# Storing the dense rows' first layer, and another spread of dense tiles over the steps of the last stage

## The chip, the cores and the metric

The kernel runs on one core of a Trainium2 chip. The metric is the time of one execution on the device in microseconds (us). The kernel before took 2900.63 us (median of 3 runs, 2894.53 to 2905.24). A core has TensorE (PE, with the weight loads shown apart as PEld), VectorE (DVE), ScalarE (ACT), GpSimd (POOL), SyncE (SP), and 16 DMA engines that all of them feed. Everything is in float32, and each float32 matmul shows as two in the trace.

## What is computed

A graph network over 100,000 nodes with 64 features and 25,000 edges (src, dst), sorted by dst. Cut to what matters here:

```python
# L0: three SAGE layers; agg(h) = mean over a node's incoming edges of h[src]
h0 = relu(batchnorm(agg(x) @ Wl0.T + x @ Wr0.T + b0))          # 64 -> 128
h1 = relu(batchnorm(agg(h0) @ Wl1.T + h0 @ Wr1.T + b1)) + h0   # 128 -> 128
u  = agg(h1) @ Wl2.T + h1 @ Wr2.T + b2                         # 128 -> 64
x  = layernorm(x + u)
# L1: one weight matrix per edge type (32), messages summed per target, mean
out = mean over incoming edges of x[src] @ rel_weight[type]
x  = layernorm(x + out + x @ self_weight + bias)
```

The batch norms take their means and variances over all nodes, so a layer must be finished for all rows before the next one's scale and shift are known.

## The kernel before

Nodes that are the target of an edge are few (at most 25,000). The kernel treats the rows in two ways. *Dense* rows are all 100,000 nodes, computed as if they had no incoming edge: 196 tiles of 512 rows (the last has 160), held transposed, features on the 128 partitions. *Edge* rows (one per edge, 49 groups of 512) carry the aggregates and overwrite the targets' rows in the output at the end.

The stages follow one another: ordering and layout (to about 70 us); "sums" (to 636), which reads x, takes the first aggregates and moments, and stores every dense tile of x, transposed, as `xT_dense`; "layer1" (about 640 to 1166); "bn1" (to 1455), the statistics of the second batch norm; "layer2" (to 1875), the edge rows of layers 2 and 3; and "tail" (from 1884), the last stage, with all dense rows and the relations.

*Layer 1.* Per dense tile: SP loads `xT` (128 KB; eight slots), PE forms the first layer with `W0_top` and `W0_bot` (256 columns each) in `pH0`, ACT takes relu into `h0d` (128 x 512, four slots), PE multiplies by `Wr1T`, VectorE takes the statistics. `h0d` is then overwritten. Between the tiles, one group of edge rows for four dense tiles. All loads and stores of this stage go through SP, in the order in which `group(g)` of its block lists them.

*The tail.* `DenseRows` computes a dense tile anew from `xT`: `first` (the two halves of W0), `relu0` on ACT, `second` (512 columns, bank `pH1`), `residual` on VectorE (maximum and addition of h0), `third` (into `pU`: U_x on `xT`, U_h on `h2`), then a first layer norm (`squares`, `root` on ACT, `first_norm` on VectorE), a second one, and the store to `out`. `shift_rows` on VectorE adds a constant to `xT` ahead of it. The program writes the work of each engine in steps G = 0 to 112, each engine's `for G in range(STEPS)`. Step G handles two dense tiles, 2G and 2G+1 (the function `tiles`), so dense tiles last from step 0 to 97. Beside them, steps 0 to 59 carry the relations (57 groups: POOL gathers 4 x 128 rows of aggregates, layer norm, transpose, product with the relation's weights, store of the messages), and steps 62 to 110 the sums (49 groups: POOL gathers 4 x 128 messages, PE sums them by target, layer norm, POOL scatters 4 x 128 finished rows into `out`). POOL does all relation gathers, then waits for the last stored message, then all message gathers, then all scatters; a scatter waits for its normalised group (`f_o`) and for the stores of the dense tiles that it overwrites (`dense.progress`).

What holds an engine back is the order of its own list, and semaphores: `u_done` (third is done), `y_done`, `h2_ready`, `loaded` and so on. Rings give the distance that one engine may run ahead of another: 8 slots of `xT`, 4 of `h0` and of `pU`, 2 of `h2`, 4 of the relations' rows.

## Time and profile before

| | us |
|---|---|
| median of 3 runs | 2900.63 |
| the profiled execution, its own time | 2900.67 |
| its span | 2899.0 |
| PE busy | 2632.8 (91%) |
| DVE busy | 1868.1 (64%) |
| POOL busy | 1712.8 (59%) |
| ACT busy | 1472.4 (51%) |

The span is from the first to the last instruction that was recorded. "Busy" is the time in which an engine had an instruction of the program under way; matmul ends are modelled, so a busy PE is not PE at its peak. PEclk is the share of full clock (2.4 GHz) that was granted to PE: 1.00 in nearly all of the span, 0.50 in its last 129 us. A row of the timeline merges instructions of one line that follow one another: its start, the time that they take, how many they are, and in brackets how long the engine was idle ahead of it and what ended that. The order of an engine's list is printed by a program, with no times in it; the digits of ring slots are left out of names there (`h_dense` is `h0_dense`, `tail_dH` is `pH0` or `pH1`).

### The profile page before, as it was taken

How to read it: one execution, taken by the hardware profiler on the slowest of the kernel's cores; microseconds unless marked ns; L12 is line 12 of the kernel's file. 1: busy time of each engine (PE TensorE's matmuls, PEld its weight loads, DVE VectorE, ACT ScalarE, POOL GpSimd, SP SyncE). 2: the span in 40 equal slices, each digit the busy share in tenths (PEclk: the TensorE clock that was granted, in tenths of full speed). 3: DMA queues.
4: the chain of work that ended last, by engine and by line, in shares of the span. 5: the costliest groups of instructions: out<-in, count | busy, mean ns of one | idle time of the engine just before them, and what ended most of it. 6: DMA issues, size and time to landing. Idle time of an engine off the chain costs nothing. (4 is left out here: it accounts for less than half of the span.)

```text
span 2899.0 us, 58588 instructions
## 1 busy us (share of the span) xinstructions
PE 2632.8 (91%) x15525; PEld 2074.4 (72%) x15525; DVE 1868.1 (64%) x6542; ACT 1472.4 (51%) x5646; POOL 1712.8 (59%) x1824
## 2 busy tenths in 40 slices
PE   2898999879999999899969999899999999999991
PEld 0786878766777777444458888777777788888891
DVE  2556556654555555233368888778888878888870
ACT  0111112115555555444424444479999997777730
POOL 0777757744333332677657777554444427777776
PEclk9999999989999999999989999999999999999955
DMA  4675758654545544578757777544444454443330
GB/s 152 182 220 150 220 151 217 185 168 143 148 151 148 152 149 140 171 211 234 226 184 231 231 229 232 156 114 116 116 114 116 113 97 113 120 120 109 100 96 21
DMA packets 488097, 452.58 MB, mean 156 GB/s; under 512 B 167578, under 2 KB 381561, under 8 KB 486931
## 3 DMA queue, kind: packets, MB, share of 16 engines
q1 hardware_dynamic: 316593, 287.04, 33.1%
q10 hardware_dynamic: 116448, 101.58, 11.4%
q0 software_dynamic: 54848, 61.56, 10.0%
q8 instruction: 85, 1.39, 0.2%
q14 instruction: 123, 1.01, 0.1%
HBM read 287.20 MB, written 163.96 MB: 156 GB/s over the span
## 5 line engine op out<-in xcount | busy, mean ns | idle before, releaser
L2368 POOL DMA_INDIRECT tail_A<-agg,tail_ue x228 | 220.0, 965 | 250.6 <-DMA tail_ue<-u_by_rel 178.9
L1349 POOL DMA_INDIRECT layer_Z<-agg,layer_idx x196 | 187.6, 957 | 302.1 <-DMA layer_Z<-x_src 253.4
L875 ACT ACTIVATE sums_xT<-sums_pRel,b_pair 128x256 f32<-128x256 f32 x196 | 92.8, 474 | 476.8 <-PE sums_pRel L939 464.9
L1469 DVE BATCH_NORM_STATS2 statD<-layer_pH 128x512 f32 (+1 forms) x196 | 136.7, 697 | 238.7 <-PE layer_pH L1371 238.7
L1781 PEld LDWEIGHTS tail_pU<-U_h,tail_dh 128*128 128x128 f32 x1568 | 236.3, 191 | 20.5
L858 POOL DMA_INDIRECT sums_Z<-in_x,sums_dst_i x196 | 201.1, 1026 | 81.4 <-issue 61.5
L2380 POOL DMA_INDIRECT tail_M<-msg_by_rel,rel_pos x196 | 187.5, 956 | 96.9 <-issue 55.9
L2025 POOL DMA_INDIRECT u_by_rel<-layer_ue,rel_pos x196 | 197.4, 1007 | 69.7 <-issue 62.1
L1781 PE MATMUL tail_pU<-U_h,tail_dh 128*128 128x128 f32 x1568 | 238.1, 274 | 0.0
L846 POOL DMA_INDIRECT sums_xs<-in_x,sums_src_i x196 | 199.2, 1016 | 60.1 <-issue 60.1
L2392 POOL DMA_INDIRECT out<-tail_M,out_idx x196 | 197.6, 1008 | 62.4 <-issue 61.2
L1777 PE MATMUL tail_pU<-U_x,tail_xT 128*128 128x256 f32 (+1 forms) x784 | 233.7, 380 | 0.0
L1767 PE MATMUL tail_dH<-tail_dh,tail_Wr1s 128*128 128x512 f32 x392 | 211.4, 621 | 3.0 <-DVE tail_dh L1863 1.8
L1371 PE MATMUL layer_pH<-layer_h0d,Wr1T 128*128 128x512 f32 x392 | 199.8, 591 | 0.9 <-DVE statD L1469 0.9
L1812 ACT ACTIVATE tail_dh<-tail_dH,tail_shift,bn 128x512 f32<-128x512 f32 x196 | 153.2, 782 | 76.7 <-PE tail_dH L1760 76.7
L1818 ACT ACTIVATE tail_sq<-tail_y 128x64 f32<-128x64 f32 (+1 forms) x784 | 189.9, 254 | 0.0
L1873 DVE SCALAR_TENSOR_TENSOR tail_y<-tail_pU,tail_small,biasC_row 128x64 f32<-128x64 f32 (+1 forms) x784 | 168.4, 278 | 6.9
L1818 ACT ACTIVATE tail_sq<-tail_pU 128x64 f32<-128x64 f32 (+1 forms) x784 | 161.5, 218 | 9.0 <-issue 5.8
L1639 DVE COPY bn_h<-bn_pH 128x512 f32<-128x512 f32 x49 | 33.9, 692 | 198.2 <-PE bn_pH L1591 198.2
L1818 ACT ACTIVATION_READ_ACCUMULATOR tail_sq<-tail_y 128x1 f32 (+1 forms) x784 | 156.8, 200 | 0.0
L1818 ACT ACTIVATION_READ_ACCUMULATOR tail_sq<-tail_pU 128x1 f32 (+1 forms) x784 | 156.6, 203 | 0.0
L219 ACT ACTIVATE layer_agg_out<-layer_run_kept,weight_col 128x128 f32<-128x128 f32 x196 | 78.9, 403 | 152.3 <-DVE layer_run_kept L214 150.1
(377 smaller groups left out, 7251.6 us busy)
## 6 DMA issues: line engine op xcount, KB each, us to landing
layer_run_dst_tile<-dst_flat SPq DMA_DIRECT2D x98, 256.0 KB
h_dst<-bn_h SPq DMA_DIRECT2D x98, 256.0 KB
sums_xd<-in_x SPq DMA_DIRECT2D x195, 128.0 KB
xT_dense<-sums_xT ACTq DMA_DIRECT2D x195, 128.0 KB
layer_xT<-xT_dense SPq DMA_DIRECT2D x195, 128.0 KB
out<-tail_o SPq DMA_DIRECT2D x195, 128.0 KB
tail_xT<-xT_dense ACTq DMA_DIRECT2D x187, 128.0 KB
sums_run_dst_tile<-dst_flat SPq DMA_DIRECT2D x49, 256.0 KB
```

The costliest lines, as they stand in the source:

```text
L846: eng.indirect_dma_start(xs[:, slot, j, 0:IN], None, x, bass.IndirectOffsetOnAxis(ap=src_i[:, t:t + 1], axis=0))\
L858: eng.indirect_dma_start(Z[:, slot, j, 0:IN], None, x, bass.IndirectOffsetOnAxis(ap=dst_i[:, t:t + 1], axis=0))\
L1349: eng.indirect_dma_start(Z[:, slot, j, IN:P], None, agg0, bass.IndirectOffsetOnAxis(ap=idx[:, slot, j:j + 1], axis=0))\
L1371: eng.matmul(pH1[:, 0:w], Wr1T[:], h0d[:, slot % 4, 0:w], start=True, stop=True).then_inc(d_h1, 1)
L1767: eng.matmul(self.pH1[:, 0:w], self.Wr1s[:], self.h0[:, slot % 4, 0:w], start=True, stop=True)\
L1777: eng.matmul(bank[:, h * 256:(h + 1) * 256], self.xT[:, slot, h * p:(h + 1) * p], U_x[:], start=True, stop=False)
L1781: ins = eng.matmul(bank[:, q * P:(q + 1) * P], self.h2[:, slot % 2, (2 * k + h) * p:(2 * k + h + 1) * p], U_h[:], start=False, stop=k == 1)
L1818: ins = eng.activation(junk[0:p, slot % 2, q, :], rows[:, q, :], ACT.Square, accum_out=sums[0:p, slot % 4, q:q + 1])
L2025: eng.indirect_dma_start(u_by_rel, bass.IndirectOffsetOnAxis(ap=rel_pos[:, t:t + 1], axis=0), ue[:, slot, j, :], None).then_inc(scattered[ ...
L2368: eng.indirect_dma_start(A[:, slot, j, :], None, agg2, bass.IndirectOffsetOnAxis(ap=ue[:, slot, j, OUT:].bitcast(I32), axis=0))\
L2380: eng.indirect_dma_start(M[:, t, :], None, msg_by_rel, bass.IndirectOffsetOnAxis(ap=rel_pos[:, t:t + 1], axis=0))\
L2392: eng.indirect_dma_start(out, bass.IndirectOffsetOnAxis(ap=out_idx[:, t:t + 1], axis=0), M[:, t, :], None, bounds_check=N_NODES - 1, oob_i ...
```

## The change

Layer 1 stores each `h0d` tile to a new array `h0_dense` in HBM (196 x 256 KB). ACT's relu waits until the store of the tile that had its slot is done. In the tail `first` and `relu0` are gone, with the small product and the two vector operations that prepared their shift: `h0` is loaded from `h0_dense` by ACT's DMA queue, behind the load of `xT`, three tiles ahead. `pH1` has two banks (the one of `pH0` is free), `h2` four slots, and `second` and `residual` run two tiles ahead of `third` instead of one.

The dense tiles are spread otherwise over the steps: one per step up to G = 59, then three per step (so they last to G = 105). Of three tiles, one comes ahead of the sums and two behind. The relations' `turn_rows` is ahead of the step's dense tile on PE.

```diff
+    h0_dense = scratch("h0_dense", [D_GROUPS + 1, P, GROUP])
 # layer 1, SP
+                def store_dense(d, slot):
+                    w = 4 * rows_of(d)
+                    eng.wait_ge(d_relu, d + 3)
+                    eng.dma_start(at(h0_dense, d)[:, 0:w], h0d[:, slot, 0:w]).then_inc(h0d_stored[slot], 16)
...
                             load_dense(g * J + j + DRING, (slot * J + j) % DRING)
+                        store_dense(g * J + j, j)
 # layer 1, ACT
-                def relu_dense(d, slot):
+                def relu_dense(d, slot, turn):
                     w = 4 * rows_of(d)
                     eng.wait_ge(d_h0, d + 1)
+                    eng.wait_ge(h0d_stored[slot % 4], 16 * (2 * turn + slot // 4) + 16)
 # tail, DenseRows
-                self.h2 = sb("dh2", [P, 2, GROUP])
+                self.h2 = sb("dh2", [P, 4, GROUP])
-                self.pH0 = psum("dH0")
+                self.h0_loaded = ring("d_h0_loaded", 4)
-                self.pH1 = psum("dH1")
+                self.pH1 = psum("dH1", 2)
+            def load_h0(self, eng, d, slot):
+                w = 4 * self.rows_of(d)
+                eng.dma_start(self.h0[:, slot % 4, 0:w], at(h0_dense, d)[:, 0:w]).then_inc(self.h0_loaded[slot % 4], 16)
-            def first(self, eng, d, slot):
...
-            def second(self, eng, d, slot):
+            def second(self, eng, d, slot, turn):
                 w = 4 * self.rows_of(d)
-                eng.wait_ge(self.h0_ready, d + 3)
-                eng.wait_ge(self.h2_ready, d + 2)
+                eng.wait_ge(self.h0_loaded[slot % 4], 16 * (turn * (self.SLOTS // 4) + slot // 4) + 16)
+                eng.wait_ge(self.h2_ready, d + 1)
...
             def tensor(self, eng, d, slot):
-                if self.exists(d + 1):
-                    self.second(eng, d + 1, slot + 1)
                 if self.exists(d + 2):
-                    self.first(eng, d + 2, (slot + 2) % self.SLOTS)
+                    self.second(eng, d + 2, *later(slot, d // self.SLOTS, 2, self.SLOTS))
                 self.third(eng, d, slot)
-            def relu0(self, eng, d, slot):
...
             def scalar(self, eng, d, slot):
                 if self.exists(d - 1):
...
                     eng.wait_ge(self.u_done, d)
                     if self.exists(d - 1 + self.SLOTS):
                         self.load(eng, d - 1 + self.SLOTS, (slot - 1) % self.SLOTS)
+                    if self.exists(d + 3):
+                        self.load_h0(eng, d + 3, slot + 3)
...
-                if self.exists(d + 2):
-                    self.relu0(eng, d + 2, slot + 2)
...
             def vector(self, eng, d, slot, turn):
-                if self.exists(d + 1):
-                    self.residual(eng, d + 1, slot + 1)
+                if self.exists(d + 2):
+                    self.residual(eng, d + 2, slot + 2)
 # tail, the steps
+            EARLY = FIRST_SUM - 2
+            def first_tile(G):
+                return G if G < EARLY else EARLY + 3 * (G - EARLY)
             def tiles(G, ahead):
-                return [d if d < dense.n + ahead else None for d in (2 * G, 2 * G + 1)]
+                return [d for d in range(first_tile(G), first_tile(G + 1)) if d < dense.n + ahead]
 # tail, PE (ACT and VectorE likewise)
                 for G in range(STEPS):
-                    for n, d in enumerate(tiles(G, 0)):
-                        if d is not None:
-                            dense.tensor(eng, d, d % dense.SLOTS)
-                        if n == 0 and in_rel(G - 2):
-                            turn_rows(G - 2)
-                        if n == 1 and in_rel(G - 2):
-                            products(G - 2)
-                        if n == 0 and in_sum(G - FIRST_SUM):
-                            sums(G - FIRST_SUM)
+                    if in_rel(G - 2):
+                        turn_rows(G - 2)
+                    for d in tiles(G, 0)[:1]:
+                        dense.tensor(eng, d, d % dense.SLOTS)
+                    if in_sum(G - FIRST_SUM):
+                        sums(G - FIRST_SUM)
+                    for d in tiles(G, 0)[1:]:
+                        dense.tensor(eng, d, d % dense.SLOTS)
+                    if in_rel(G - 2):
+                        products(G - 2)
```

On PE, one step of the sums part before: the sums of a group (L277, L284), then two tiles, each `second` (L1767), `first` of a later tile (L1759, L1760) and `third` (L1777, L1781).

```order
L277 MATMUL tail_pR<-tail_M,tail_run_R 128x64 x10
L284 MATMUL tail_pR<-tail_run_kept,tail_run_Q 128x64 x4
L1767 MATMUL tail_dH<-tail_dh,tail_Wr1s 128x512
L1759 MATMUL tail_dH<-tail_xT,W_top 128x256
L1760 MATMUL tail_dH<-tail_xT,W_bot 128x256
L1777 MATMUL tail_pU<-U_x,tail_xT 128x256
L1781 MATMUL tail_pU<-U_h,tail_dh 128x128 x2
```

And the start of the same step now; `second` is L1776 and `third` L1787 and L1791.

```order
L277 MATMUL tail_pR<-tail_M,tail_run_R 128x64 x10
L284 MATMUL tail_pR<-tail_run_kept,tail_run_Q 128x64 x4
L1776 MATMUL tail_dH<-tail_dh,tail_Wr1s 128x512
L1787 MATMUL tail_pU<-U_x,tail_xT 128x256
L1791 MATMUL tail_pU<-U_h,tail_dh 128x128 x2
L1787 MATMUL tail_pU<-U_x,tail_xT 128x256
L1791 MATMUL tail_pU<-U_h,tail_dh 128x128 x2
L1776 MATMUL tail_dH<-tail_dh,tail_Wr1s 128x512
```

The two halves of W0 are gone, and three `second` and `third` pairs stand in a step instead of two.

On ACT, two tiles of the sums part before, from the load of `xT`; L1818 are the squares, L1826 the roots, L1812 the relu.

```order
L1742 DMA tail_xT<-xT_dense 128x256
L1818 ACTIVATE tail_sq,tail_small<-tail_pU 128x64 x4
L1812 ACTIVATE tail_dh<-tail_dH,tail_shift,bn 128x512
L1826 ACTIVATE tail_small<-tail_small,eps_col 128x4
L1818 ACTIVATE tail_sq,tail_small<-tail_y 128x64 x4
L1826 ACTIVATE tail_small<-tail_small,eps_col 128x4
```

The same tile now; L1758 is the load of h0.

```order
L1754 DMA tail_xT<-xT_dense 128x256
L1758 DMA tail_dh<-h_dense 128x512
L1817 ACTIVATE tail_sq,tail_small<-tail_pU 128x64 x4
L1825 ACTIVATE tail_small<-tail_small,eps_col 128x4
L1817 ACTIVATE tail_sq,tail_small<-tail_y 128x64 x4
L1825 ACTIVATE tail_small<-tail_small,eps_col 128x4
```

The relu has gone from between the squares and the root, and a second load stands behind the first, both behind ACT's wait for `third` of the tile before.

On SP in layer 1, from a group's last store to the next group's; before, four loads of `xT` stood together here.

```order
L1306 DMA h_src<-layer_h0e 128x512
...
L1302 DMA layer_xT<-xT_dense 128x256
...
L1311 DMA h_dense<-layer_h0d 128x512
...
L1302 DMA layer_xT<-xT_dense 128x256
...
L1311 DMA h_dense<-layer_h0d 128x512
...
L1302 DMA layer_xT<-xT_dense 128x256
...
L1311 DMA h_dense<-layer_h0d 128x512
```

Behind each load a store of 256 KB now waits for its relu.

## Rows read from the trace of the kernel before

**Rows 1.** Busy time by stage: stretch, length; last three: PEclk, DMA share, GB/s

```profile
700.00:1100.00 400.00, 400.00 (x1917) 284.39 (x1916) 208.65 (x420) 225.63 (x385) 154.13 (x193) 1.00 0.51 152
1340.00:1440.00 100.00, 92.05 (x311) 46.02 (x310) 33.05 (x53) 44.13 (x68) 75.68 (x80) 1.00 0.81 233
1920.00:2340.00 420.00, 418.51 (x2375) 332.05 (x2374) 354.88 (x1604) 399.90 (x2273) 196.94 (x204) 1.00 0.44 114
2420.00:2720.00 300.00, 300.00 (x1905) 259.07 (x1904) 262.28 (x1099) 225.34 (x1280) 228.24 (x236) 1.00 0.42 115
```

**Rows 2.** The relation gathers' line: ns min/median/max, first and last start

```profile
L2368 POOL DMA_INDIRECT tail_A<-agg,tail_ue x228: 942/947/1185, 1887.6 to 2344.3; - x114
```

**Rows 3.** Timeline, relation part, SP and POOL: start, us taken, what

```profile
2120.94 0.43 SPq L2326 DMA_DIRECT2D tail_ue<-u_by_rel  x1
...
2124.10 0.95 POOL L2368 DMA_INDIRECT tail_A<-agg,tail_ue  x1 [2.65 <-DMA tail_ue<-u_by_rel]
2125.35 1.09 POOL L2368 DMA_INDIRECT tail_A<-agg,tail_ue  x1 [0.30 <-issue]
```

**Rows 4.** The chain of waits, relation part: start, us, what

```profile
1928.02 1.06 PE tail_dH L1767 x2
...
2285.32 1.05 PE tail_dH L1767 x2
```

**Rows 5.** Timeline, the end, of PE, ACT and POOL

```profile
2823.18 4.47 PE L277 MATMUL tail_pR<-tail_M,tail_run_R 128*128 128x64 f32 x20
...
2829.16 4.47 PE L277 MATMUL tail_pR<-tail_M,tail_run_R 128*128 128x64 f32 x20
...
2838.70 1.43 ACT L2449 ACTIVATE tail_M<-tail_ye,tail_std 128x64 f32<-128x64 f32 x4 [0.44 <-DVE tail_std L2507]
...
2887.32 0.98 POOL L2392 DMA_INDIRECT out<-tail_M,out_idx  x1 [0.30 <-issue]
2888.61 0.98 POOL L2392 DMA_INDIRECT out<-tail_M,out_idx  x1 [0.30 <-issue]
```

**Rows 6.** Layer 1's second product: ns min/median/max, first and last start

```profile
L1371 PE MATMUL layer_pH<-layer_h0d,Wr1T x392: 299/592/668, 658.2 to 1165.2; 128*128 128x512 f32 x195, 128*128 128x160 f32 x1
```

**Rows 7.** Timeline of PE, a step of the sums part

```profile
2600.96 2.34 PE L277 MATMUL tail_pR<-tail_M,tail_run_R 128*128 128x64 f32 x20
...
2604.04 1.08 PE L1767 MATMUL tail_dH<-tail_dh,tail_Wr1s 128*128 128x512 f32 x2
2604.95 0.59 PE L1759 MATMUL tail_dH<-tail_xT,W_top 128*128 128x256 f32 x2
...
2605.81 0.59 PE L1777 MATMUL tail_pU<-U_x,tail_xT 128*128 128x256 f32 x2
...
2611.05 2.34 PE L277 MATMUL tail_pR<-tail_M,tail_run_R 128*128 128x64 f32 x20
```

**Rows 8.** Timeline of DVE, a step of the relation part

```profile
2124.57 0.17 DVE L2505 RECIPROCAL tail_std<-tail_std 128x4 f32<-128x4 f32 x1
...
2126.18 0.74 DVE L1863 SCALAR_TENSOR_TENSOR tail_dh<-tail_dH,tail_shift,tail_dh 128x512 f32<-128x512 f32 x1
...
2128.76 0.37 DVE L2496 BATCH_NORM_AGGREGATE tail_mv<-tail_stats 128x2 f32<-128x6 f32 x4
...
2129.24 0.75 DVE L1863 SCALAR_TENSOR_TENSOR tail_dh<-tail_dH,tail_shift,tail_dh 128x512 f32<-128x512 f32 x1
```

**Rows 9.** Timeline of ACT, a relu of the tail

```profile
2606.02 0.78 ACT L1812 ACTIVATE tail_dh<-tail_dH,tail_shift,bn 128x512 f32<-128x512 f32 x1 [0.97 <-PE tail_dH L1760]
```

**Rows 10.** Timeline of DVE, its wait in a step of the sums part

```profile
2607.01 0.18 DVE L1870 RECIPROCAL tail_small<-tail_small 128x4 f32<-128x4 f32 x1 [0.47 <-ACT tail_small L1826]
```

**Rows 11.** Busy time in stretches of 3 us; PE first, PEclk third from the end

```profile
1428.00:1431.00 3.00, 1.75 (x6) 0.45 (x4) 1.10 (x2) 1.55 (x2) 2.39 (x3) 1.00 0.97 270
...
2757.00:2760.00 3.00, 1.71 (x16) 1.57 (x15) 2.66 (x13) 2.11 (x18) 2.39 (x3) 1.00 0.45 146
2760.00:2763.00 3.00, 2.39 (x12) 2.42 (x12) 2.75 (x11) 2.94 (x16) 2.39 (x3) 0.52 0.08 25
```

More of the change, by code:

```diff
@@ L1333, in _ @@
                     group(g, g % 2, g // 2)
+                for slot in range(4):
+                    eng.wait_ge(h0d_stored[slot], 16 * E_GROUPS + 16)
                 for slot in range(2):
@@ L1425, in _ @@
                     eng.sem_inc(h0_stored[slot], 16)
-                def relu_dense(d, slot):
+                for slot in range(4):
+                    eng.sem_inc(h0d_stored[slot], 16)
+                def relu_dense(d, slot, turn):
                     w = 4 * rows_of(d)
                     eng.wait_ge(d_h0, d + 1)
+                    eng.wait_ge(h0d_stored[slot % 4], 16 * (2 * turn + slot // 4) + 16)
                     eng.activation(h0d[:, slot % 4, 0:w], pH0[:, slot % 2, 0:w], ACT.Relu, bias=SH0D, scale=SC0).then_inc(d_relu, 1)
@@ L1447, in group @@
                         if not isinstance(d, int) or d + 2 <= D_GROUPS:
-                            relu_dense(d + 2, slot * J + j + 2)
+                            relu_dense(d + 2, slot * J + j + 2, turn)
                         if more and j == 0:
@@ L1717, in __init__ @@
                 self.sum1, self.std1, self.r1, self.sum2, self.std2, self.r2 = (small[:, i] for i in range(6))
[L1718 removed]
+                self.h0_loaded = ring("d_h0_loaded", 4)
                 self.BUF = 4
[L1720 removed]
+                self.pH1 = psum("dH1", 2)
                 self.pU = psum("pU", 4)
                 self.loaded, self.stored = ring("d_loaded", self.SLOTS), ring("d_stored", 4)
[L1723 to L1724 removed]
+                self.shifted, self.second_done, self.h2_ready = (sem(f"d_{n}") for n in ("shifted", "second", "h2"))
                 self.u_done, self.y_done, self.o_done = (sem(f"d_{n}") for n in ("u", "y", "o"))
@@ L1772, in third @@
                 p = self.rows_of(d)
+                eng.wait_ge(self.shifted, d + 1)
                 eng.wait_ge(self.y_done, d + 1)
@@ L1792, in start_tensor @@
                     .then_inc(self.s_rows, 1)
-                eng.wait_ge(self.s_ready, 2)
-                eng.matmul(self.pU[:, 2, 0:1], W0_top[:], self.shift[:, 0:1], start=True, stop=True).then_inc(self.s_rows, 1)
-                eng.wait_ge(self.s_ready, 6)
-                self.first(eng, 0, 0)
-                self.first(eng, 1, 1)
-                self.second(eng, 0, 0)
+                eng.wait_ge(self.s_ready, 3)
+                self.second(eng, 0, 0, 0)
+                self.second(eng, 1, 1, 0)
             def tensor(self, eng, d, slot):
-                if self.exists(d + 1):
-                    self.second(eng, d + 1, slot + 1)
                 if self.exists(d + 2):
-                    self.first(eng, d + 2, (slot + 2) % self.SLOTS)
+                    self.second(eng, d + 2, *later(slot, d // self.SLOTS, 2, self.SLOTS))
                 self.third(eng, d, slot)
-            def relu0(self, eng, d, slot):
-                w = 4 * self.rows_of(d)
-                eng.wait_ge(self.first_done, d + 1)
-                eng.activation(self.h0[:, slot % 4, 0:w], self.pH0[:, 0:w], ACT.Relu, bias=self.shift[:, 1:2], scale=SC0)\
-                    .then_inc(self.h0_ready, 1)
             def squares(self, eng, d, slot, norm, rows, junk, sums):
@@ L2340, in _ @@
                     for d in tiles(G, 4):
-                        if d is not None and dense.exists(d - 4):
+                        if dense.exists(d - 4):
                             dense.store(eng, d - 4, d % 4)
@@ L2548, in _ @@
                         runs.select(eng, g + 1, (g + 1) % 2, (g + 1) // 2)
-                    for n, d in enumerate(tiles(G, 3)):
-                        if d is not None:
-                            dense.vector(eng, d, d % dense.SLOTS, d // dense.SLOTS)
-                        if n == 0:
-                            if in_rel(G):
-                                aggregate(0, G)
-                            if in_sum(g):
-                                second_sum(g)
-                        if n == 1 and in_sum(g):
-                            aggregate(1, g)
-                    if G == (dense.n + 3) // 2:
+                    for d in tiles(G, 3)[:1]:
+                        dense.vector(eng, d, d % dense.SLOTS, d // dense.SLOTS)
+                    if in_rel(G):
+                        aggregate(0, G)
+                    if in_sum(g):
+                        second_sum(g)
+                    for d in tiles(G, 3)[1:]:
+                        dense.vector(eng, d, d % dense.SLOTS, d // dense.SLOTS)
+                    if in_sum(g):
+                        aggregate(1, g)
+                    if dense.n + 2 in tiles(G, 3):
                         dense.finish_vector(eng)
```

70 lines of the change are left out of this document (28 added, 42 removed).

## The prediction

> **What bounds the kernel now.** The page's busy shares are means over stages with different limits, so I read it first and then the busy times by stage, the gathers of POOL, the chain of waits, and one step of the last stage on each engine. By stage [rows 1] the reader is to see where PE is the limit: in layer 1 (700 to 1100 us) PE is busy all the time and the DMA engines 0.51 of it, at 152 GB/s; in the last stage's relation part (1920 to 2340) PE 418.5 of 420 us with ACT right behind, 399.9; in its sums part (2420 to 2720) PE 300.0 of 300. So a matmul taken from the last stage is time, as long as nothing else is near. POOL is the one to check. Its first gather of the last stage starts at 1887.6 [rows 2], and it has three lots of work in turn: 228 gathers for the relations, 196 gathers of messages, 196 scatters to the output. In the relation part it waits [rows 3]: a gather starts 2.65 us late, released by the load of tail_ue. So there POOL is slowed by the pace of the steps. One relation step lasts 8.12 us: the chain's matmul L1767 stands at 1928.02 and 44 steps later at 2285.32 [rows 4]. After 2380 POOL never rests, and it ends the kernel: the last result to scatter is ready at 2840.1, the last scatter starts 49 us later, at 2888.61 [rows 5]. The kernel before therefore has two limits of almost the same length behind 2380, PE's work up to 2840 and POOL's up to 2889, and both start only when the relation part is over.
>
> **The sum.** All times of one profiled execution: span 2899.0, its own time 2900.7, which is the median of the runs shown (2900.63).
>
> *Layer 1.* Added: 196 stores of 256 KB (one is shorter), all on SP's queue, behind each tile's load [the order of SP in front]. No matmul or activation changes. A tile's L1371 comes every (1165.2 - 658.2)/195 = 2.6 us [rows 6], a group of four tiles lasts 10.4 us and moves 152 GB/s x 10.4 = 1.58 MB; with 1.05 MB more it needs 253 GB/s. At the rate the DMA engines reach while busy, 152/0.51 = 298 GB/s, their share rises to about 0.85. The nearest row is the stage at 1340 to 1440: 0.81 busy at 233 GB/s, with PE 92% busy [rows 1]. PE does not wait for stores, except through ACT: h0d has four slots, and ACT now waits for the store of tile d-4. The store for the first tile of a group is issued last among agg, the dst rows and h0_src, some 900 KB, about 3 us at 298 GB/s, plus its own 0.9 and a landing of 2: 6 to 7 us after the group's last scale, and ACT wants the slot 3 tiles = 7.8 us after it. It just fits. Bounds: 0; and 2.63 MB at 233 GB/s = 11.3 us a group, 49 x 0.9 = +44. I take +5, near the lower end, since neither the share nor the slot is quite used up.
>
> *Start of the last stage.* One small product, two vector steps and two first tiles go, 3 to 4 us; the same cold start is left. From the first gather to the pace I count 8 us.
>
> *Relation part, now one dense tile a step.* Cost of a dense tile on PE: (2611.05 - 2604.04)/2 = 3.51 us, of which W_top and W_bot take 2604.95 to 2605.81, 0.86 [rows 7]; 2.65 is left. PE: 8.12 - 3.51 - 0.86 = 3.75 us a step. VectorE: the relation's own work is 2124.57 to 2126.18, 1.61, a tile 2126.18 to 2128.76, 2.58, and the aggregate 0.48 up to 2129.24 [rows 8]: 4.67. ScalarE: 399.9/420 x 8.12 = 7.73 with two tiles; without two relus of 0.78 [rows 9] and the relation's 2.0 (the normalisation L2449 is 1.43 of it, as in [rows 5]) a tile is 2.1, so 4.1, with 0.4 for the second DMA issue 4.5. POOL: four gathers at 1.25 [rows 3], 5.0, and with the slower ones (1.39 apart) 5.15. POOL becomes the longest, and nothing of it is hidden. I take 5.6, not 5.15: PE would idle a third of each step, and its clock may fall now and then (below). 57 steps x 5.6 = 319. Ends: 5.15, and PE's 3.75 at half clock, 7.2 (L277 takes 4.47 us there [rows 5] and 2.34 at full [rows 7]): 294 to 410. Behind it three steps with a tile alone, 3 x 4.8 = 14, then two with three tiles, 20.
>
> *Sums part, now three tiles a step.* VectorE: a step takes 10.09 us with two tiles (2600.96 to 2611.05, [rows 7]), less a wait of 0.47 for ACT [rows 10] that a third tile fills, plus 2.58: 12.2. PE: 3.08 for the sums (2600.96 to 2604.04) and 3 x 2.65 = 11.0. So VectorE takes PE's place as the bound. Is h0 there in time? The load for tile d+3 is issued by ACT when third(d-1) is done, and second(d+3) stands only two places later on PE. Where the sums lie between, 5.7 us pass; where only second and third lie between, 2.65. The trigger to the first use of a load is 3.16 us in the row pair SP 2120.94 and POOL 2124.10 [rows 3], for 130 KB; behind the load of xT and twice the size I count 0.8 more, 4.0 at most. PE's own cycle through that wait is then 4.0 + 2.65 + 3.08 + 2.65 = 12.4 (load; second and third; sums; second and third). The two are equal within what I can read; I take 12.4. Ends: 12.1 (VectorE without any wait) and 14.4 (load 6 us). (196 - 66)/3 = 43.3 steps x 12.4 = 537; ends 524 and 624.
>
> *End.* Dense tiles end at step 105, sums at 110. The sums alone run at 2829.16 - 2823.18 = 5.98 us a group [rows 5], since PE's clock falls once the tiles are gone [rows 11]: 5 x 6.2 = 31; from the last sums to the last normalised row 5; four scatters 5; from the last scatter to the end of the span 9.4. POOL is no limit any more: its gathers start at about 2240, are done 196 x 1.25 = 245 us later, and the scatters, 1.29 us each [rows 5], catch up with the results (5.2 us a group against 12.4) before 2700. 31 + 5 + 5 + 10 = 51.
>
> Together 1887.6 + 8 + 319 + 14 + 20 + 537 + 51 = 2837; + 5 = 2842; + 1.7 outside the span = 2844.
>
> **A rule against the change.** PE's clock: with 1.71 us of work in the three us from 2757 it stood at 0.52 (1.2 GHz) in the next three, while with 1.75 us in the three from 1428 it stayed at 2.4 GHz [rows 11]. A relation step with 3.75 us of work in 5.6 lies close to that. The Trainium skill, "TensorE: Matmul & The Clock Gate", section "HAM oscillation — how this bites in real kernels", says that a loop whose matmuls are short against the waits between them falls back to the slow clock at each turn. By that rule each of the 57 steps would run at half clock, 7.2 us, and the sum would be 2935; by the row at 1428 it would be 2819.
>
> **Rivals.**
> 1. *Forecast*, 2844, own range 2805 to 2885: POOL about sets the relation part, VectorE and the h0 wait share the sums part. Chance 0.56.
> 2. *Nothing is lost at the seams*: 5.15 and 12.1 a step. 2844 - 26 - 13 = 2805. For it: POOL's back-to-back pitch is steady. Against: engines that are all within 1 us of each other rarely add up without waits. 0.11.
> 3. *The h0 load decides the sums part* (the slower side). second(d+3) on PE waits at the two tiles that stand together; with 6 us from trigger to use the cycle is 14.4 us, 43.3 x 2.0 = +87: 2931. It decides against the change from 57/43.3 = 1.3 us more a step, a load of 5.3 us. For it: ACT issues it only after its own queue, xT goes first, and three times 512 KB a step cross the DMA engines. Against: they are 0.42 busy there now [rows 1], and go to about 0.65. 0.14.
> 4. *Layer 1 becomes bound by the DMA engines*: +44, 2883; the gain is half eaten. For it: 253 GB/s is more than any stage here shows. Against: at 233 GB/s there is still PE 92% busy. 0.10.
> 5. *PE's clock stays low in the relation part*, as above: 57 x 1.6 = +91, 2935. For it: PE's third of idle time. Against: at half clock PE has no idle time left, and it was idle time that stood ahead of the fall [rows 11]. 0.09.
> That the change would not do what it says has no room: the stores, loads and removed products all stand in the order.
>
> **The numbers.** No change that a measurement can tell is within 0.5%, 2886 to 2915. Faster: nearly all of 1 and 2, half of 4 and a little of 5, 0.72. Same: the upper edge of 1, the rest of 4, the lower edges of 3 and 5, 0.12. Slower: 0.16. The range reaches from a little under case 2 into case 3: 2792 to 2935.
>
> **What would show it.** Relation steps 5.2 to 6 us apart with POOL gathers nearly back to back; sums steps 12.1 to 13 us with VectorE over 90% busy; PE idle before L1776 at one tile in three, for a us or two, released by a DMA; layer 1 as long as before, DMA share about 0.85; POOL waiting for ACT at the end. It is wrong if a sums step takes over 13.7 us, a relation step over 6.6, or if layer 1 grows by more than 20 us.

## The result, and the profile after

The changed kernel takes **2877.6 us** (median of 5 runs, 2876.2 to 2879.3) against 2900.6 (2894.5 to 2908.2) of the kernel before on the same chip: ratio **0.9917, 95% interval 0.9898 to 0.9936**. That is 0.8% faster, 23 us where 57 were forecast: the direction was right, the size was not. From the page, the totals (busy us, share of the span, instructions):

```profile
span 2875.9 us, 57628 instructions
PE 2497.9 (87%) x14739; PEld 1932.4 (67%) x14739; DVE 1870.8 (65%) x6540; ACT 1365.6 (47%) x5450; POOL 1706.9 (59%) x1824
```

By stage (the stretch, its length, the busy us and instructions of PE, PEld, VectorE, ScalarE and POOL, then PE's granted clock, the share of the DMA engines and GB/s):

```profile
700.00:1100.00 400.00, 400.00 (x1920) 284.78 (x1919) 209.20 (x424) 224.56 (x383) 152.04 (x190) 1.00 0.78 252
1900.00:2200.00 300.00, 216.69 (x1207) 163.21 (x1206) 229.98 (x1107) 217.47 (x1223) 193.29 (x204) 0.88 0.57 156
2290.00:2790.00 500.00, 444.92 (x2727) 364.77 (x2725) 435.00 (x1791) 344.40 (x2297) 312.04 (x319) 1.00 0.60 173
```

The first window is layer 1: PE is busy without a gap, as in [rows 1], although the DMA engines now move 252 GB/s instead of 152. The two others are the relation part and the sums part of the last stage. In neither is any engine busy all the time: PE has 72% and 89%, VectorE 77% and 87%, POOL 64% and 62%. Where no engine is full, the time is in the waits between them, so they come next (engine and line, releaser: us in total, times, longest us; three rows of 1900 to 2200, four of 2290 to 2790).

```profile
PE tail_pR L2401 <- DVE tail_msg L2520: 81.8, 50, 2.1
POOL tail_A L2366 <- ACT tail_x L2448: 51.8, 42, 2.3
DVE tail_dh L1859 <- PE tail_dH L1776: 39.6, 50, 1.6
...
PE tail_dH L1776 <- DMA tail_dh<-h_dense: 51.5, 66, 2.6
DVE tail_run_R L262 <- DMA tail_run_dst_tile<-dst_flat: 22.7, 37, 1.7
DVE tail_o L1883 <- DVE tail_small L1877: 20.9, 117, 0.5
PE tail_dH L1776 <- DVE tail_dh L1859: 2.0, 3, 0.7
```

The first three name a loop. PE's transposes (L2401), which the change puts at the head of a step, wait for VectorE's copy of the messages (L2520), as they write into the bank `tail_pR` that it reads; second (L1776) stands behind them; VectorE's residual (L1859) waits for second, and behind it on VectorE stand the rest of the dense tile, the factors and the next copy of the messages. One turn of it, in rows of the timeline (start, duration, operation, and in brackets the idle time before it and what ended it; VectorE, then PE, then POOL):

```profile
2064.97 0.42 DVE L2520 COPY tail_msg<-tail_pR 128x256 f32<-128x256 f32 x1
2066.97 0.75 DVE L1859 SCALAR_TENSOR_TENSOR tail_dh<-tail_dH,tail_shift,tail_dh 128x512 f32<-128x512 f32 x1 [0.60 <-PE tail_dH L1776]
2070.87 0.42 DVE L2520 COPY tail_msg<-tail_pR 128x256 f32<-128x256 f32 x1
...
2065.54 0.41 PE L2401 MATMUL tail_pR<-ident,tail_x 128*128 128x128 f32 x2 [2.00 <-DVE tail_msg L2520]
2065.79 1.14 PE L1776 MATMUL tail_dH<-tail_dh,tail_Wr1s 128*128 128x512 f32 x2
2066.73 1.06 PE L1787 MATMUL tail_pU<-U_x,tail_xT 128*128 128x256 f32 x2
...
2064.75 0.94 POOL L2366 DMA_INDIRECT tail_A<-agg,tail_ue  x1 [1.88 <-ACT tail_x L2448]
```

From copy to residual 2.0 us, from residual to the next copy 3.9. The 56 pitches of L2520 (from one start to the next) between 1905.04 and 2238.94 have a mean of 5.96 us and a median of 5.71; the most frequent are 5.61 and 5.62. In 24 of them the granted clock is 0.71 to 0.80, that is, it stood at 1.2 GHz for a part of the turn, as in the one above, where L1787 takes 1.06 us instead of 0.60. Eight of the 24 are 5.9 to 6.1 us long, fourteen 6.2 to 7.1, and two near the end 7.5 and 8.5. Of the other 32, two at the end are 4.5 us and the rest 5.5 to 5.8. In the chain of waits of 2290 to 2790 the load of the targets has the largest share, 31.5%. On SP and VectorE that looks so (SPq is a DMA issue of SP; three rows of SP, then two of VectorE):

```profile
2498.33 11.20 SPq L1769 DMA_DIRECT2D out<-tail_o  x3
2509.58 0.43 SPq L250 DMA_DIRECT2D tail_run_dst_tile<-dst_flat  x1
2510.06 0.45 SPq L2327 DMA_DIRECT2D tail_ye<-y_dst  x1
...
2511.34 0.42 DVE L1883 TENSOR_TENSOR tail_o<-tail_y,tail_small 128x256 f32<-128x256 f32 x1 [0.17 <-DVE tail_small L1877]
2513.18 1.43 DVE L262 TENSOR_SCALAR tail_run_R<-tail_run_dst_tile,dst_col 128x512 f32<-128x512 int32 x4 [0.28 <-DMA tail_run_dst_tile<-dst_flat]
```

SP's queue is in order, and a step's load of the targets (L250) stands behind the step's three stores of finished rows (L1769), each of which waits for VectorE. So the load goes out at 2509.58 and VectorE wants it 3.3 us later; it lands too late by the 0.28 us in brackets, and in 37 steps by 22.7 us together. In the kernel before, with two stores ahead of it, the same load goes out 5.4 us before its use in most steps, and VectorE doesn't wait for it. A sums step takes (2797.84 - 2270.73)/41 = 12.86 us (first and 42nd start of the means, L297).

**Where the missing gain is.** From POOL's first gather to the first sums the forecast had 361 us, the trace has 1881.29 to 2267.32, 386: +25. From there to the end of the span it had 588, the trace 609: +20. Against that the profiled execution reached the last stage 6 us earlier than that of before, and the 5 us for layer 1 were not needed: 2844 + 45 - 6 - 5 = 2878. The 6 us are chance: in the runs below that have the same layer 1 the first gather starts anywhere from 1880.2 to 1893.0.

### The profile page after: what moved, and what is told of

Read it like the earlier page. It is cut to its first block and busy times, and to the rows that moved or that the text cites. A ratio compares the mean times of both kernels' runs of the same rounds, so it can differ in the third digit from the quotient of the medians.

```text
span 2875.9 us, 57628 instructions
## 1 busy us (share of the span) xinstructions
PE 2497.9 (87%) x14739; PEld 1932.4 (67%) x14739; DVE 1870.8 (65%) x6540; ACT 1365.6 (47%) x5450; POOL 1706.9 (59%) x1824
## 5 line engine op out<-in xcount | busy, mean ns | idle before, releaser
L1776 PE MATMUL tail_dH<-tail_dh,tail_Wr1s 128*128 128x512 f32 x392 | 228.0, 665 | 69.1 <-DMA tail_dh<-h_dense 62.0
L1791 PEld LDWEIGHTS tail_pU<-U_h,tail_dh 128*128 128x128 f32 x1568 | 251.6, 202 | 25.4
L1787 PE MATMUL tail_pU<-U_x,tail_xT 128*128 128x256 f32 (+1 forms) x784 | 251.2, 404 | 0.0
L1791 PE MATMUL tail_pU<-U_h,tail_dh 128*128 128x128 f32 x1568 | 250.0, 284 | 0.0
L1787 PEld LDWEIGHTS tail_pU<-U_x,tail_xT 128*128 128x128 f32 (+1 forms) x784 | 143.2, 204 | 102.3 <-issue 96.4
L1859 DVE SCALAR_TENSOR_TENSOR tail_dh<-tail_dH,tail_shift,tail_dh 128x512 f32<-128x512 f32 x196 | 145.2, 741 | 53.7 <-PE tail_dH L1776 53.7
L1443 ACT ACTIVATE layer_h0d<-layer_pH,bn 128x512 f32<-128x512 f32 x196 | 150.3, 768 | 8.1
```

The lines of the kernel that those rows point to most:

```text
L1776: eng.matmul(self.pH1[:, slot % 2, 0:w], self.Wr1s[:], self.h0[:, slot % 4, 0:w], start=True, stop=True)\
L1787: eng.matmul(bank[:, h * 256:(h + 1) * 256], self.xT[:, slot, h * p:(h + 1) * p], U_x[:], start=True, stop=False)
L1791: ins = eng.matmul(bank[:, q * P:(q + 1) * P], self.h2[:, slot % 4, (2 * k + h) * p:(2 * k + h + 1) * p], U_h[:], start=False, stop=k == 1)
L1859: eng.scalar_tensor_tensor(self.h2[:, slot % 4, 0:w], self.pH1[:, slot % 2, 0:w], self.shift[:, 2:3], self.h0[:, slot % 4, 0:w], ALU.max, ...
```

## The experiments

All times are medians, each timed in five rounds with the kernel before beside it; ratios are to that kernel. Theory A says that the missing gain is in orders and queues (the loop, SP's queue, the reach of the h0 loads), the rivals that it is in the engines' work, in layer 1 or in PE's clock.

**1. SP's loads ahead of its stores.**
```diff
                     g = G - FIRST_SUM
-                    for d in tiles(G, 4):
-                        if dense.exists(d - 4):
-                            dense.store(eng, d - 4, d % 4)
                     if G > 0 and in_rel(G + 3):
...
                         if g + 2 >= 2:
                             load_y(g + 2)
+                    for d in tiles(G, 4):
+                        if dense.exists(d - 4):
+                            dense.store(eng, d - 4, d % 4)
```


> The changed kernel with one thing turned round on SP in the last stage: a step's loads of ue, ye and the targets (and the store of msg) are issued ahead of the stores of the finished dense rows, not behind them. Theory A (a queue): in the sums part VectorE waits 24.7 us in all, 39 times, for the load of the targets, which SP issues only behind three stores that wait for VectorE's own results; with the load first this wait goes, and the sums step of 12.85 us becomes 12.3: 2877 - 22 = 2855, at the least 2867 if PE's wait for h0 takes half of it over. Theory B (the work itself is longer than I read, or the DMA engines are loaded): the wait moves to the next operation, within 4 us of 2877.

2854.6 us, 0.9857 (0.9836 to 0.9878): 23 us less than the changed kernel. The load that VectorE uses at 2515.48 now goes out a whole step earlier, 15.4 us ahead (the one that SP issues at 2512.18 is for the step after), and L262 no longer waits:

```profile
2500.12 0.43 SPq L250 DMA_DIRECT2D tail_run_dst_tile<-dst_flat  x1
...
2515.48 1.43 DVE L262 TENSOR_SCALAR tail_run_R<-tail_run_dst_tile,dst_col 128x512 f32<-128x512 int32 x4
```

The saving is what the waits of VectorE added up to. A sums step is 12.33 us in the mean, so without this wait the forecast's 12.4 holds. PE's waits for h0 halve by themselves (27.0 us of 51.5); that PE was in part only ahead of a VectorE that was late is a reading of it, not tested.

**2. Eight slots for h0.**
```diff
-                self.h0 = sb("dh0", [P, 4, GROUP])
+                self.h0 = sb("dh0", [P, 8, GROUP])
...
-                    if self.exists(d + 3):
-                        self.load_h0(eng, d + 3, slot + 3)
+                    if self.exists(d + 7):
+                        self.load_h0(eng, d + 7, slot + 7)
```


> The changed kernel with eight slots for the stored first layer in the last stage instead of four, each load issued four tiles earlier. Theory A (latency): PE waits 54.5 us in all, 68 times, for these loads; now each has four more tiles, some 16 us, to land, so PE's waits for h0 go to nearly nothing; VectorE still waits for the targets, so of the 12.85 us a step some 0.3 goes: 2877 - 13 = 2864. Theory B (PE only waits there because it is ahead of VectorE, which sets the pace): PE's waits move to another line (y or the residual) and the time stays within 4 us of 2877. Theory C (bandwidth, not latency): PE still waits for h0, since the same bytes come at the same rate.

2871.9 us, 0.9907 (0.9892 to 0.9922): 6 us less, which is hardly clear of the noise, as the intervals of the two ratios overlap; between the two theories and nearer to B. The sums step is 12.86 us as before, so eight slots alone give nothing there; what the trace shows shorter lies ahead of it, from the first gather to the first sums (376 us instead of 386). In the sums part PE no longer waits for a load; it waits for VectorE instead, whose wait for the targets is as long as ever:

```profile
PE tail_dH L1776 <- DVE tail_dh L1859: 58.7, 55, 1.6
DVE tail_run_R L262 <- DMA tail_run_dst_tile<-dst_flat: 24.4, 37, 1.8
```

**3. Both.**
```diff
+                self.h0 = sb("dh0", [P, 8, GROUP])
...
                             load_y(g + 2)
+                    for d in tiles(G, 4):
...
```


> The two edits together: loads ahead of stores on SP, and eight slots for h0. Theory A: both waits are gone, the sums part goes at the pace of the work alone, VectorE 11.2 us and PE 11.4 us busy of a step: 11.8 to 12.2 a step, 43 x 0.85 = -37: 2840. If only one of the two waits mattered, the same as the better of the two single edits. Theory B: within 4 us of 2877.

2840.4 us, 0.9805 (0.9791 to 0.9819): 37 us less, more than the 23 and 6 of the single edits together. In the sums step alone: 12.86 with neither edit, 12.86 with eight slots, 12.33 with the loads first, 12.15 with both. It is 12.0 us in two of three cases and 12.15 in the mean (2267.12 to 2765.35 for 41), which is the forecast's VectorE bound of 12.1. With VectorE's own wait gone, the h0 loads are next; with both gone VectorE sets the pace.

**4. The transposes behind the dense tile.**
```diff
-                    if in_rel(G - 2):
-                        turn_rows(G - 2)
                     for d in tiles(G, 0)[:1]:
                         dense.tensor(eng, d, d % dense.SLOTS)
+                    if in_rel(G - 2):
+                        turn_rows(G - 2)
```


> The changed kernel with PE's transposes of the relation rows moved back behind the step's dense tile. Theory A (a loop between PE and VectorE): in the relation part PE begins a step with the transposes, which wait for VectorE's copy of the messages (81.8 us in 300); second of the dense tile stands behind them, and VectorE's residual waits for it (39.6 us), with the rest of VectorE's step and the next copy behind: 5.8 us a step. With the transposes behind the tile, second no longer waits for the copy, the loop is cut, and a step goes down to POOL's 5.15 to 5.3: 57 x 0.55 = -31: 2846. Rival (the pace is ScalarE's or POOL's, or PE's clock, which falls 24 times in the relation part): the step stays at 5.8, within 5 us of 2877, or is longer by the wait of the products for ScalarE's copy, which now has no tile to hide behind: 57 x 0.5 = +28: 2905.

2842.2 us, 0.9807 (0.9787 to 0.9827): 35 us less. A relation step's median falls from 5.71 to 5.04 us, about four of POOL's gathers at 1.25, its mean from 5.96 to 5.40. From the first gather to the first sums it is 352 us instead of 386, and behind that 609 as in the changed kernel, so the gain is in the relation part alone. The loop is cut; the products now wait for ScalarE's copy (row of waits, 1900 to 2200), but that wait is inside a step that POOL sets:

```profile
PE tail_pR L2410 <- ACT tail_x1T L2439: 64.0, 54, 2.3
```

**5. The stores of layer 1 alone, in the kernel before.** The edit is the layer 1 half of the change; the last stage is untouched.
```diff
+                        store_dense(g * J + j, j)
...
+                    eng.wait_ge(h0d_stored[slot % 4], 16 * (2 * turn + slot // 4) + 16)
```

> The kernel before with layer 1 of the changed kernel alone: the 196 stores of the dense rows' first layer, which nothing reads; the last stage is as before. Theory A (the stores are hidden): the trace of the changed kernel has PE busy 400 of 400 us in layer 1 with the DMA engines at 0.78, so within 4 us of before, 2899. Rival (part of the missing gain went here, by a slower layer 1 or a later start of what follows): before + 10 to + 25.

2898.5 us against 2898.7, 0.9996 (0.9987 to 1.0005). Some 50 MB of stores cost nothing that can be measured.

**6. The new spread and order alone, in the kernel before.**
```diff
-                return [d if d < dense.n + ahead else None for d in (2 * G, 2 * G + 1)]
+                return [d for d in range(first_tile(G), first_tile(G + 1)) if d < dense.n + ahead]
...
+                    if in_rel(G - 2):
+                        turn_rows(G - 2)
+                    for d in tiles(G, 0)[:1]:
+                        dense.tensor(eng, d, d % dense.SLOTS)
...
```


> The kernel before with the new order of the last stage alone: one dense tile a relation step with the transposes in front, then three tiles a step; the first layer is still computed there. Theory A: relation step 5.8 to 6.2 (the same loop between PE and VectorE, with 0.86 more on PE inside it), 57 x 6.0 = 342; sums part bound by PE, 3.08 + 3 x 3.51 = 13.6, with the wait for the targets hidden beside it, 43.3 x 13.8 = 598; with start 8, three and two steps 34 and end 51 the tail is 1033 against 1011 before: 2898 + 20 = 2918. So the spread by itself gives nothing and costs something, and the removed products carry the gain. Rival (the spread is worth a gain of its own, as POOL's work starts earlier): 2880 or less.

2998.8 us, **1.0354** (1.0336 to 1.0372). The sums part is as expected, 13.59 us a step in the mean; the relation step is 7.39 where 6.0 was expected. Rows of PE, then of ScalarE, then of VectorE, in one step:

```profile
2101.10 0.41 PE L2408 MATMUL tail_pR<-ident,tail_x 128*128 128x128 f32 x2 [1.60 <-DVE tail_msg L2527]
2101.34 1.02 PE L1767 MATMUL tail_dH<-tail_dh,tail_Wr1s 128*128 128x512 f32 x2
2102.64 0.59 PE L1760 MATMUL tail_dH<-tail_xT,W_bot 128*128 128x256 f32 x2
2105.84 0.66 PE L2417 MATMUL tail_pR<-rel_W,tail_x1T 64*128 64x64 f32 x8 [0.85 <-ACT tail_x1T L2446]
...
2103.27 0.78 ACT L1812 ACTIVATE tail_dh<-tail_dH,tail_shift,bn 128x512 f32<-128x512 f32 x1 [2.15 <-PE tail_dH L1760]
2105.42 0.36 ACT L2446 ACTIVATE tail_x1T<-tail_pR 128x256 f32<-128x256 f32 x1
...
2104.26 0.18 DVE L1870 RECIPROCAL tail_small<-tail_small 128x4 f32<-128x4 f32 x1 [1.11 <-ACT tail_small L1826]
2107.24 0.18 DVE L2510 RECIPROCAL tail_std<-tail_std 128x4 f32<-128x4 f32 x1 [0.46 <-ACT tail_std L2450]
```

The loop is there too, and longer: ScalarE's relu (L1812) waits 2.15 us for the tile's last product of the first layer, which stands behind transposes and second; behind that relu stand root (L1826, for which VectorE waits 1.11 us), the squares, ScalarE's copy, the normalisation and the root of the factors (L2450), for which VectorE waits 0.46 us just before its next copy of the messages. The products wait for ScalarE's copy too, but they are done a microsecond before that. At the upper clock this loop is 7.0 us (most pitches). The 18 turns of 7.8 to 8.7 us are those in which the granted clock is 0.78 to 0.80; from 1940 to 2280 it is 0.92 in the mean.

**7. The loads with the old spread and order** (two tiles a step, the transposes between them).
```diff
-                return [d for d in range(first_tile(G), first_tile(G + 1)) if d < dense.n + ahead]
+                return [d if d < dense.n + ahead else None for d in (2 * G, 2 * G + 1)]
...
+                        if n == 0 and in_rel(G - 2):
+                            turn_rows(G - 2)
...
```

> The changed kernel with the old spread and the old order in the steps: two dense tiles in every step, the transposes between them; the first layer is stored and loaded as in the change. Theory A: relation step by VectorE, 1.61 + 2 x 2.58 + 0.48 = 7.25, with some waits 7.6, 57 x 7.6 = 433; POOL's 196 message gathers begin then at about 2335 and with the scatters take 196 x 2.54 = 498 us without rest: 2833, and the end 12: 2845, POOL being the limit and PE's gain of the sums part lost beside it. That is better than the changed kernel by 30: the new spread would then cost more than it gives. Rival (the new spread is what makes the loads pay): 2877 or more.

2868.5 us, 0.9903 (0.9888 to 0.9918): 9 us better than the changed kernel, not 30, and the intervals of the two ratios overlap. POOL works from 2344.69 to 2851.17 without rest, so what counts is when the relation part ends. Its step is 7.54 us, about the 7.6 that was expected, so the step isn't what the expectation missed: the message gathers start at 2344.69 where 2335 was put, from there to the end of the span it is 517 us where 510 were, and the median is 5 us above the traced execution. The 7.54 is longer than VectorE's work of 7.25. In the chain of waits of 1950 to 2250 the loads of h0 have the largest share, 20.8%. Four of its pieces, start and duration:

```profile
1961.59 4.72 DMA tail_dh<-h_dense
1996.54 1.05 PE tail_dH L1776 x2
2003.81 3.83 DMA tail_dh<-h_dense
2029.21 5.26 DMA tail_dh<-h_dense
```

**8. A filler for PE's clock.** Two products more in each relation step of the changed kernel, ahead of the transposes.
```diff
...
+                for _ in range(2):
+                    eng.matmul(self.pH1[:, slot % 2, :], self.Wr1s[:], self.h0[:, slot % 4, :], start=True, stop=True)
...
                     if in_rel(G - 2):
+                        dense.filler(eng, G + 2, *later(G % dense.SLOTS, G // dense.SLOTS, 2, dense.SLOTS))
                         turn_rows(G - 2)
```


> The changed kernel with two more products of 128x512 in each relation step, at the place where PE waits for VectorE's copy of the messages (the operands of second for the step's tile, into the bank that second overwrites; nothing reads them): 1.2 us of PE work a step in a wait of 1.6. Theory A (PE's falls of clock cost next to nothing there, the loop's waits do): within 6 us of 2877, later rather than earlier, since now and then the filler reaches over the wait. Rival (the 24 falls of the clock in the relation part are what stretches the step from 5.15 to 5.8): the clock stays at its upper level, the step shortens to 5.3, 2877 - 28 = 2849.

2864.6 us, 0.9881 (0.9866 to 0.9896): 13 us less, with 1.98 us more of PE in every step. Both expectations missed; the truth is between. The window of 1900 to 2200:

```profile
1900.00:2200.00 300.00, 292.60 (x1479) 185.01 (x1478) 240.84 (x1162) 226.79 (x1276) 202.94 (x216) 1.00 0.60 161
```

The granted clock is 1.00 in this window (0.88 in the changed kernel), and the pitch is 5.62 us in the median and 5.74 in the mean, after 5.71 and 5.96. Of the long ones of 6.2 us and more two are left, both at a granted clock of 1.00, and one of 11.4 us at 2203.5, in which PE waits 4.3 us for a load of h0. So the loop is 5.6 us at 2.4 GHz. In the changed kernel the fourteen turns of 6.2 to 7.1 us are 14 us longer together than fourteen of 5.6, and the eight of 5.9 to 6.1 another 3: the falls cost some 17 us, the two turns near the end not counted, and the filler gives 13 back.

**9. All three edits together** (the diffs of 1, 2 and 4).

> The three edits that gained, together: loads ahead of the stores on SP, eight slots for h0, and the transposes behind the dense tile. They act in different parts of the last stage, the first two in the sums part (-37), the third in the relation part (-35), so theory A has them add up: 2877 - 72 = 2805. Rival (a shorter relation part only moves the wait, since POOL's gathers of messages or ScalarE come next): 2820 to 2840.

2804.1 us, 0.9675 (0.9661 to 0.9689): 74 us less than the changed kernel, about the sum of 37 and 35. They act in different parts and add up.

**10. The same, with the transposes between second and third.**
```diff
                     self.second(eng, d + 2, *later(slot, d // self.SLOTS, 2, self.SLOTS))
+                between()
                 self.third(eng, d, slot)
...
-                        dense.tensor(eng, d, d % dense.SLOTS)
-                    if in_rel(G - 2):
-                        turn_rows(G - 2)
+                        dense.tensor(eng, d, d % dense.SLOTS, lambda: turn_rows(G - 2) if in_rel(G - 2) else None)
```


> As the kernel with all three edits, but the transposes stand between second and third of the dense tile. Theory A: what matters is only that second doesn't wait for VectorE's copy of the messages; here it doesn't, and in addition ScalarE's copy of the transposed rows (64 us of PE's waits in 280 with the transposes behind) hides behind third, so PE's waits shrink while the step stays at POOL's 5.1 to 5.2: 2800 to 2806, the same within the measurement or a little less. Rival (third must not wait for VectorE's copy either): the step returns to 5.8: 2840.

**2795.5 us, 0.9654** (0.9641 to 0.9667), the lowest of all: 102 us less than the kernel before. Its interval overlaps with that of experiment 9, so that it is the better of the two is not shown by the times alone. Two rows of waits of 1900 to 2200, the windows of both parts, and two rows of POOL:

```profile
PE tail_pR L2402 <- DVE tail_msg L2519: 40.4, 52, 2.3
PE tail_pR L2411 <- ACT tail_x1T L2438: 30.9, 52, 3.6
...
1900.00:2180.00 280.00, 213.32 (x1296) 150.65 (x1295) 240.97 (x1187) 229.84 (x1297) 205.82 (x216) 0.98 0.67 174
2280.00:2740.00 460.00, 423.39 (x2656) 351.96 (x2655) 419.82 (x1746) 335.65 (x2242) 296.19 (x302) 1.00 0.61 177
...
2062.29 0.95 POOL L2367 DMA_INDIRECT tail_A<-agg,tail_ue  x1 [0.30 <-issue]
2063.54 0.95 POOL L2367 DMA_INDIRECT tail_A<-agg,tail_ue  x1 [0.30 <-issue]
```

PE's wait for ScalarE's copy is half of that in experiment 4, the granted clock is 0.98, and the mean step is 5.19 us where experiment 9 has 5.30. POOL gathers every 1.25 us: the forecast's lower end of 5.15 a step holds once the loop is gone.

**11. Two tiles a step, eight slots.** The spread of experiment 7 with the edit of experiment 2.

> The changed kernel with the old spread (two dense tiles in every step) and now eight slots for h0. With four slots this came out at 2868 where 2845 was expected; its chain of waits in the relation part is 21% loads of h0, and POOL works without rest from the last relation step to its last scatter. Theory A: the loads were what stretched its relation step from 7.25 to 7.54; with eight slots it is 7.3, POOL begins the message gathers 14 us earlier, and the end comes 14 us earlier: 2854, still bound by POOL. Rival (ScalarE's and VectorE's work as such is 7.5 a step): 2868.

2844.9 us, 0.9824 (0.981 to 0.9837): 24 us less than with four slots. The direction is theory A's, the size larger: the relation step is 7.27 (7.25 in the median), 15 us in all over 57 steps; of the other 9, some 5 come from this, that the traced execution of experiment 7 lay 5 us below its median, and some 4 lie between the last relation step and the first sums.

**12. The new spread alone, transposes behind.** Experiment 6 with the edit of experiment 4.

> The kernel before with the new spread alone, but the transposes behind the dense tile. With the transposes in front it came out at 2999 where 2918 was expected, with 7.39 us a relation step: there the loop runs over ScalarE too (its relu of the first layer waits for PE's first product, which stands behind the transposes and second; the squares, the copy and the normalisation stand behind that relu). Theory A (the same loop, longer by the relu): with the transposes behind the tile the loop is cut and a step is PE's 4.6 plus a wait of 0.9 for ScalarE's copy, 5.7: 2999 - 57 x 1.7 = 2902. Rival (the first layer's one bank and ScalarE's work keep the step long by themselves): 2980 or more.

2869.5 us, 0.9910 (0.9894 to 0.9925): 129 us less than experiment 6 by moving two transposes in the program. The step is 5.26 us, even below the 5.7 I had put. I had counted PE's 4.6 and a wait of 0.9 one after the other; PE's wait for that copy is 34.2 us in 53 steps (1900 to 2180), 0.65 each, at a granted clock of 1.00. Against the kernel before it is 28 us less, with nothing stored: the new spread has a gain of its own, which the transposes at the head of the step more than took back in experiment 6.

## Why the size was wrong

**Layer 1: right, but priced dearer than it was.** The share of the DMA engines is 0.78 at 252 GB/s where 0.85 was foreseen, and PE stays at 400.00 of 400. Experiment 5 puts the price at nothing; the 5 us were a reserve. Rival 4 is out.

**Relation part: the step that failed, and the larger one.** The forecast compared the work of the four engines (3.75, 4.67, 4.5, 5.15), took the longest and added 0.45 for slack: 5.6, over 57 steps. It was 5.96, +20 us. The price of one engine beside the others says nothing on a loop that passes from one to the other and back: the transposes were moved from between two tiles to the head of the step, and so ahead of second, as the diff shows; [rows 8] leave out the copy of the messages, which in the kernel before starts at 2124.86, ahead of both residuals. Worked out, that loop is 2.0 + 3.9 us in the rows above. Experiment 4 cuts it: 35 us, and the step falls to POOL's. That 5.6 is also the most frequent pitch is luck: the forecast had it as POOL's 5.15 with slack, and it is the loop at 2.4 GHz. "POOL gathers nearly back to back" was wrong in the changed kernel (51.8 us of waits for ScalarE in 300) and holds in experiment 10.

**PE's clock: half a rival.** Rival 5 had the clock low in all 57 steps, 7.2 us each. It fell in 24 of 56 turns, in fourteen of them with about 1 us each. The forecast had it as part of the 0.45 us of slack, without a size of its own. The experiment with the filler gives 13 us for it. The rule of the Trainium skill ("TensorE: Matmul & The Clock Gate", section "HAM oscillation — how this bites in real kernels") on loops whose matmuls are short against the waits between them has the clock fall at every turn. The trace agrees in part: here, with 3.6 us of PE work in a turn of 5.6, the clock falls, but in 24 of 56 turns, and the granted clock of 1900 to 2200 is 0.88, not 0.5. The busy share alone doesn't order the runs: PE is 72% busy at 0.88, 68% at 0.92 (experiment 6), 75% at 0.94 (experiment 4, 1900 to 2180) and 76% at 0.98 (experiment 10), where 4 of 56 turns are left with a fall; in the sums part it is 89% at 1.00.

**Sums part: a term left out.** 12.4 a step was forecast, 12.86 measured, +19 us over 41 steps. VectorE's 12.1 was right (12.0 in experiments 3 and 10), and the h0 load was seen as the rival; but SP's queue was not gone through. The load of the targets was not in the sum at all, although the third store ahead of it came with the change. Experiment 1 gives the price: 23 us, and the step without that wait is 12.33. The h0 loads alone are worth 6 at most, and nothing in the sums step; behind the first wait 14 (37 - 23), of which the step has 0.18 x 41 = 7. Rival 3 (14.4 us a step, slower than before) did not come. Rival 2 (5.15 and 12.1 a step, 2805) is what the kernel of experiment 10 comes to, with 5.19, 12.15 and 2795.5, once the loop and the two waits are gone.

**End.** 51 us from the last dense tile were forecast, 62 measured: PE's last L1787 stands at 2813.39, the span ends at 2875.9. Six groups were left, not five, and the first two came 11.2 and 10.0 us behind the one ahead of them (means L297 at 2810.35, 2821.59, 2831.58), not 6: VectorE still had the second norms of the last tiles to do, up to 2831.11. In experiments 3 and 10 the same two take 9.6 and 7.7, so part of it is SP's queue again. From the first sums to the last tile it was 546 us against 537: at 12.86 a step the tiles ran out after 42.5 steps, not 43.3. So the +20 behind the first sums is +9 and +11.

**The signs of being wrong.** None of the three that the forecast named came (a sums step over 13.7 us, a relation step over 6.6, layer 1 longer by 20): two terms that were 6% and 4% too short were enough, since the whole gain that was forecast is 2% of the time.

**The gain itself.** The removed products are worth what the loop they stood in is worth. With the new spread and the transposes in front, the stored first layer saves 121 us (2998.8 to 2877.6); with the transposes behind, 27 (2869.5 to 2842.2); with the old spread 30, and 53 with eight slots. The new spread without the stored layer costs 100 us with the transposes in front and saves 28 with them behind. The forecast took PE's 0.86 us a tile as the saving, and ScalarE's relu only as work, not as a link of the loop.

## What to carry to other kernels

When a change makes four engines nearly equal, compare loops, not engines: start at an operation that waits, follow what stands behind it in each queue until the same line comes again, and add those durations; that sum is the step, if it is longer than the work of the fullest engine. When an operation is moved to the head of a step, ask what else its engine must now hold back, and when a store is added or trebled in a queue, look at which load stands behind it. Two waits in one step can hide each other: in the sums step the one edit alone gives nothing, the other 0.53 us, and both 0.70.

## What the runs showed of the hardware

- 252 GB/s at a share of 0.78 beside a PE that is never idle, with 1.05 MB more a group than before: 323 GB/s while busy, where the same stage of before has 152/0.51 = 298.
- A filler of PE work in a wait made the kernel 13 us faster without doing anything useful, with the granted clock at 1.00 instead of 0.88 from 1900 to 2200.
- The loads of 256 KB in the chain of experiment 7 took 3.6 to 5.3 us, the issue by ScalarE's queue not counted, where the forecast had put 4.0 at most from trigger to use; the DMA engines were 0.71 busy at 195 GB/s in the window from 1940 to 2280.
